# First GEMM of a top-k MoE layer as seven block products over a pair of hidden blocks and a pair of batches

## The edit

Expert 0 keeps the plain first GEMM. For experts 1 to 7 the first GEMM of a pair of hidden blocks (2 blocks of 128 units, called a pair) and of both batches is one 2 by 2 block product: the width in halves, the pair, and the two batches. It is computed in Winograd's form of Strassen's scheme: seven block products in place of eight, each of 2 blocks of the width by 3 matmuls. Four sums of weight blocks (S1 to S4, VectorE) and four sums of token blocks (T1 to T4, VectorE) are made in fp32 and split like the others; the products are added up partly in PSUM and partly by VectorE (U2, U3, C22, C21, C12). The hidden units of batch 0 go on to the second GEMM at once, those of batch 1 are kept in SBUF (hid1), and their second GEMM is done after that of batch 0, with the blocks in reverse. Both batches' tokens of the next expert are turned into operands during that second part. Split weights are no longer kept for the expert: w1 has a ring of two pairs, w2 one of four blocks, so 12 of 16 blocks of w2 are loaded and split twice for experts 1 to 7, and all of w1 and w2 twice for expert 0. The sum of the gate parts and the move of the rows to where the scatter reads them is done by GpSimd (promote_pool). The core of the diff:

```diff
-        weights = keep("weights", [P, KF, 4, D], F32R)
-        W1_HIGH, W1_LOW, W2_HIGH, W2_LOW = range(4)
-        hf = keep("hf", [P, 2, CAP], F32)
-        hh = keep("hh", [P, 2, CAP], F32R)
-        hl = keep("hl", [P, 2, CAP], F32R)
...
+        whl = keep("whl", [P, 2, 2, 14, P], F32R)
+        w2hl = keep("w2hl", [P, 4, 2, D], F32R)
+        HIGH, LOW = range(2)
+        xo = keep("xo", [P, 2, 7, 2, CAP], F32R)
+        mix = keep("mix", [P, 3 * CAP], F32)
+        hid0 = overlay("hid0", [P, 4, CAP], F32)
+        hid0_low = keep("hid0_low", [P, 4, CAP], F32R)
+        hh = keep("hh", [P, 4, CAP], F32R)
+        wsum = keep("wsum", [P, 8, P], F32)
 
...
+        A11, A12, A22, S1, S2, S3, S4 = range(7)
+        B11, B21, B22, T1, T2, T3, T4 = range(7)
+        NP = KF // 2
+        COMBINED = 5
+        U2_IS, U3_IS, C22_IS, C21_IS, C12_IS = range(1, COMBINED + 1)
+        P1_IS, P6_IS, P5_IS, P7_IS, P2_IS, P4_IS, P3_IS = range(1, 8)
+        V, U2, U3 = (mix[:, i * CAP:(i + 1) * CAP] for i in range(3))
+        SUMS, B12_COPY = mix[:, 0:2 * CAP], mix[:, 2 * CAP:2 * CAP + 2 * P]
+        SLOTS_AT = {1: 0, 3: 1}
+        GATHER_AT = {2: 0, 4: 1}
+        TOKENS_AT = {1: 0, 4: 1, 7: 2, 10: 3}
+        PROMOTE_AT = 12
+        RUN_ON = 2
...
+        def w1_sums_dve(dve, e, p):
+            n = pairs_before(e, p)
+            dve.wait_ge(*w1_landed(e, 0, p))
+            if not (isinstance(e, int) and e == 1 and p == 0):
+                dve.wait_ge(w1_low, pair_no(e, 0, p))
+            a11, a12 = raw1[:, p % 2, 0:2, 0:P], raw1[:, p % 2, 2:4, 0:P]
+            a21, a22 = raw1[:, p % 2, 0:2, P:2 * P], raw1[:, p % 2, 2:4, P:2 * P]
+            s1, s2, s3, s4 = (wsum[:, 2 * i:2 * i + 2, :] for i in range(4))
+            dve.tensor_tensor(s1, a21, a22, ALU.add).then_inc(w1_sums, 1)
+            dve.tensor_tensor(s3, a11, a21, ALU.subtract)
+            dve.wait_ge(w1_sums, n * 3 + 1)
+            dve.tensor_tensor(s2, s1, a11, ALU.subtract).then_inc(w1_sums, 1)
+            dve.wait_ge(w1_sums, n * 3 + 2)
+            dve.tensor_tensor(s4, a12, s2, ALU.subtract).then_inc(w1_sums, 1)
...
+        def w1_low_pool(pool, e, b, p):
+            high, low = whl[:, p % 2, HIGH, :, :].bitcast(F32), whl[:, p % 2, LOW, :, :]
+            pool.wait_ge(w1_high, pair_no(e, b, p) + 1)
+            if is_plain(e):
+                for half in range(2):
+                    last = pool.tensor_tensor(low[:, 4 * half:4 * half + 4, :].rearrange("p i f -> p (i f)"),
+                                              raw1[:, p % 2, 2 * half:2 * half + 2, :].rearrange("p k f -> p (k f)"),
+                                              high[:, 4 * half:4 * half + 4, :].rearrange("p i f -> p (i f)"),
+                                              ALU.subtract)
+                last.then_inc(w1_low, 1)
+            else:
+                pool.tensor_tensor(low[:, 2 * A11:2 * A11 + 4, :], raw1[:, p % 2, :, 0:P],
+                                   high[:, 2 * A11:2 * A11 + 4, :], ALU.subtract)
+                pool.tensor_tensor(low[:, 2 * A22:2 * A22 + 2, :], raw1[:, p % 2, 2:4, P:2 * P],
+                                   high[:, 2 * A22:2 * A22 + 2, :], ALU.subtract)
+                pool.wait_ge(w1_sum_high, pairs_before(e, p) + 1)
+                pool.tensor_tensor(low[:, 2 * S1:2 * S1 + 4, :], wsum[:, 0:4, :], high[:, 2 * S1:2 * S1 + 4, :],
+                                   ALU.subtract)
+                pool.tensor_tensor(low[:, 2 * S3:2 * S3 + 4, :], wsum[:, 4:8, :], high[:, 2 * S3:2 * S3 + 4, :],
+                                   ALU.subtract).then_inc(w1_low, 1)
...
+        def product(pe, bk, p, w, x, adds=False):
+            for k in range(2):
+                for part, xpart in ((HIGH, HIGH), (HIGH, LOW), (LOW, HIGH)):
+                    last = pe.matmul(bk[:, :], whl[:, p % 2, part, 2 * w + k, :], xo[:, xpart, x, k, :],
+                                     start=(not adds and k == 0 and part == HIGH and xpart == HIGH),
+                                     stop=(k == 1 and part == LOW), skip_group_check=adds)
+            last.then_inc(product_done, 1)
...
+        def products_pe(pe, e, p):
+            n = pairs_before(e, p)
+            very_first = isinstance(e, int) and e == 1 and p == 0
+            pe.wait_ge(w1_low, pair_no(e, 0, p) + 1)
+            if p == 0:
+                pe.wait_ge(xo_split, e * NC)
+            if very_first:
+                pe.wait_ge(h_act, 2 * KF - 1)
+            else:
+                pe.wait_ge(c11_act, n)
+            product(pe, BANK_A, p, A11, B11)
+            if very_first:
+                pe.wait_ge(h_act, 2 * KF)
+            else:
+                pe.wait_ge(combined, n * COMBINED - COMBINED + C21_IS)
+            product(pe, BANK_B, p, S2, T2)
+            if not very_first:
+                pe.wait_ge(combined, n * COMBINED)
+            product(pe, BANK_D, p, S1, T1)
+            for at, b in SLOTS_AT.items():
+                if p == at + 2 and not (isinstance(e, int) and e + 1 == E):
+                    pe.wait_ge(slots_got, e * 2 + 2 + b + 1)
+            product(pe, BANK_G, p, S3, T3)
+            pe.wait_ge(p1_copied, n + 1)
+            product(pe, BANK_A, p, A12, B21, adds=True)
+            pe.wait_ge(combined, n * COMBINED + U2_IS)
+            product(pe, BANK_B, p, A22, T4)
+            pe.wait_ge(combined, n * COMBINED + C22_IS)
+            product(pe, BANK_D, p, S4, B22, adds=True)
...
+        def hidden_act(act, e, p):
+            n = pairs_before(e, p)
+            f0, f1 = 2 * p, 2 * p + 1
+            act.wait_ge(product_done, n * 7 + P2_IS)
+            act.wait_ge(y_sum, step_no(e, 0, f0) - 3)
+            act.activation(hid0[:, f0 % 4, :], BANK_A[:, :], ACT.Gelu).then_inc(c11_act, 1)
+            act.wait_ge(c11_act, n + 1)
+            act.activation(hh[:, f0 % 4, :], hid0[:, f0 % 4, :], ACT.Copy).then_inc(h_high, 1)
+            act.wait_ge(combined, n * COMBINED + C22_IS)
+            act.activation(hid1[:, f1, :], hid1[:, f1, :], ACT.Gelu).then_inc(c22_act, 1)
+            act.wait_ge(combined, n * COMBINED + C21_IS)
+            act.activation(hid0[:, f1 % 4, :], hid0[:, f1 % 4, :], ACT.Gelu).then_inc(c21_act, 1)
+            act.wait_ge(c21_act, n + 1)
+            act.wait_ge(y_sum, step_no(e, 0, f1) - 3)
+            act.activation(hh[:, f1 % 4, :], hid0[:, f1 % 4, :], ACT.Copy).then_inc(h_high, 1)
+            act.wait_ge(combined, n * COMBINED + C12_IS)
+            act.activation(hid1[:, f0, :], hid1[:, f0, :], ACT.Gelu).then_inc(c12_act, 1)
...
+        def combine_dve(dve, e, p):
+            n = pairs_before(e, p)
+            f0, f1 = 2 * p, 2 * p + 1
+            dve.wait_ge(product_done, n * 7 + P6_IS)
+            dve.wait_ge(p1_copied, n + 1)
+            dve.tensor_tensor(U2, BANK_B[:, :], V, ALU.add).then_inc(combined, 1)
+            dve.wait_ge(product_done, n * 7 + P7_IS)
+            dve.wait_ge(combined, n * COMBINED + U2_IS)
+            dve.tensor_tensor(U3, BANK_G[:, :], U2, ALU.add).then_inc(combined, 1)
+            dve.wait_ge(combined, n * COMBINED + U3_IS)
+            dve.tensor_tensor(hid1[:, f1, :], BANK_D[:, :], U3, ALU.add).then_inc(combined, 1)
+            dve.wait_ge(product_done, n * 7 + P4_IS)
+            dve.wait_ge(y_sum, step_no(e, 0, f1) - 3)
+            dve.tensor_tensor(hid0[:, f1 % 4, :], BANK_B[:, :], U3, ALU.add).then_inc(combined, 1)
+            split_first_dve(dve, e, f0)
+            dve.wait_ge(product_done, n * 7 + P3_IS)
+            dve.tensor_tensor(hid1[:, f0, :], BANK_D[:, :], U2, ALU.add).then_inc(combined, 1)
+            split_first_dve(dve, e, f1)
...
+        def high_second_act(act, e, s):
+            f = block_of(e, 1, s)
+            act.wait_ge(c22_act if f % 2 else c12_act, pairs_before(e, f // 2) + 1)
+            act.wait_ge(y_sum, step_no(e, 1, s) - 3)
+            act.activation(hh[:, s % 4, :], hid1[:, f, :], ACT.Copy).then_inc(h_high, 1)
...
+        def split_second_dve(dve, e, s):
+            f = block_of(e, 1, s)
+            dve.wait_ge(h_high, step_no(e, 1, s) + 1)
+            dve.tensor_tensor(hid1_low[:, f, :], hid1[:, f, :], hh[:, s % 4, :].bitcast(F32), ALU.subtract)\
+               .then_inc(h_split, 1)
...
+        def operands_high_act(act, e, c):
+            zero, one = operand_banks(e, c)
+            act.wait_ge(xo_turned, e * NC - NC + c + 1)
+            act.activation(B12_COPY, one[:, 0:2 * P], ACT.Copy)
+            act.activation(columns(HIGH, B11, B21 + 1, c), zero[:, :].rearrange("p (k t) -> p k t", k=KD), ACT.Copy)
+            act.activation(columns(HIGH, B22, B22 + 1, c), one[:, 2 * P:4 * P].rearrange("p (k t) -> p k t", k=2),
+                           ACT.Copy).then_inc(xo_high, 1)
...
+        def operands_mix_dve(dve, e, c):
+            zero, one = operand_banks(e, c)
+            no = e * NC - NC + c
+            t1, t2, t3, t4 = (SUMS[:, i * 2 * P:(i + 1) * 2 * P] for i in range(4))
+            dve.wait_ge(xo_high, no + 1)
```

(209 more changed lines are left out.)

581 lines of the change are left out of this document (359 added, 222 removed).

## The program it belongs to

```python
def ffn(x, gate_w, w1, w2):          # x (2, 2048, 512), w1 (8, 512, 2048), w2 (8, 2048, 512)
    scores = jnp.einsum('ntd,ed->nte', x, gate_w)
    probs = jax.nn.softmax(scores, axis=-1)
    g, m = jax.lax.top_k(probs.transpose(0, 2, 1), 512)
    xin = x[batch_idx, m]
    h = jnp.einsum('nekd,edf->nekf', xin, w1)
    h = jax.nn.gelu(h, approximate=False)
    h = jnp.einsum('nekf,efd->nekd', h, w2)
    return jnp.zeros_like(x).at[batch_idx, m].add(g[..., None] * h)
x = x + jnp.tanh(g_xattn[0]) * xattn(layernorm(x), ctx, mask, ...)
x = x + jnp.tanh(g_ffn[0]) * ffn(layernorm(x), gate_w, w1, w2)
```

## Where the time went without the edit

| | before |
|---|---|
| median of 3 runs | 1648.33 us (1648.24 to 1652.52) |
| the profiled execution: its time, its span | 1650.06 us, 1648.3 us |
| TensorE matmul busy | 1577.9 us, 96% |
| VectorE busy | 785.9 us, 48% |
| ScalarE busy | 399.7 us, 24% |
| GpSimd busy | 463.6 us, 28% |
| mean granted clock of TensorE | 0.985 |
| DMA | 132.39 MB, 80 GB/s |

### Profiler output for the unedited kernel

One profiled execution on the slowest core, in us unless ns is written; L12 is line 12 of the kernel. 1 busy time (PEld: TensorE's weight loads), 2 busy tenths in 40 slices (PEclk: granted clock), 3 DMA queues, 4 the chain that ended last, 5 costly groups with the idle time before them and its releaser, 6 DMA issues.

```text
span 1648.3 us, 21121 instructions
## 1 busy us (share of the span) xinstructions
PE 1577.9 (96%) x7489; PEld 1273.7 (77%) x7489; DVE 785.9 (48%) x1271; ACT 399.7 (24%) x819; POOL 463.6 (28%) x381
## 2 busy tenths in 40 slices
PE   6887599999999999999999999999999999999997
PEld 6454477888888888888888888888888888888885
DVE  1378797564235533554346523554256434553221
ACT  1784222222113311222123211231122212221111
POOL 1266422334014401333034301341033302430101
PEclk9998799999999999999999999999999999999998
DMA  6175433334023410334033402342043402330202
GB/s 221 52 247 188 153 89 90 71 114 107 16 37 112 115 44 8 94 113 91 0 65 113 102 25 25 110 111 60 0 102 102 102 0 51 119 85 26 26 1 26
DMA packets 116577, 132.39 MB, mean 80 GB/s; under 512 B 6714, under 2 KB 73286, under 8 KB 116533
## 3 DMA queue, kind: packets, MB, share of 16 engines
q1 hardware_dynamic: 102133, 98.24, 18.7%
q0 software_dynamic: 14400, 33.56, 11.2%
HBM read 98.23 MB, written 33.55 MB: 80 GB/s over the span
## 4 chain that ended last, share of the span: by engine, by line
PE 86%; DVE 7%; issue 3%; ACT 2%; POOL 1%; DMA 1%; POOLq 0%; SPq 0%; DVEq 0%; ACTq 0%
PE bank L970 40%; PE bank L950 40%; PE bank L995 2%; PE bank L512 1%; DVE hl L1060 1%; PE bank L530 1%; DVE atleast L833 1%; PE bank L360 1%; DVE st L751 1%; DVE weights L1118 1%; DVE hh L1058 1%; DVE y L1084 0%; DMA ctx_raw<-in_ctx 0%; PE bank L382 0%; ACT xT L580 0%
## 5 line engine op out<-in xcount | busy, mean ns | idle before, releaser
L950 PE MATMUL bank<-xTh,weights 128*128 128x512 f32 x2048 | 674.2, 390 | 1.4 <-DVE xTl L1051 1.4
L970 PE MATMUL bank<-weights,hh 128*128 128x512 f32 x2048 | 640.0, 394 | 2.2 <-DVE y L1084 1.9
L1058 DVE CAST hh<-hf 128x512 fp32r<-128x512 f32 x256 | 112.3, 439 | 721.0 <-ACT hf L1068 716.2
L950 PEld LDWEIGHTS bank<-xTh,weights 128*128 128x128 f32 x2048 | 385.8, 188 | 82.1 <-DVE xTl L1051 1.8
L970 PEld LDWEIGHTS bank<-weights,hh 128*128 128x128 f32 x2048 | 377.8, 188 | 79.8 <-issue 5.3
L1068 ACT ACTIVATE hf<-bank 128x512 f32<-128x512 f32 x256 | 153.1, 598 | 1139.6 <-PE bank L950 1137.0
L970 PE MATMUL bank<-weights,hl 128*128 128x512 f32 x1024 | 399.4, 390 | 0.0
L950 PE MATMUL bank<-xTl,weights 128*128 128x512 f32 x1024 | 399.4, 390 | 0.0
L1102 POOL TENSOR_TENSOR weights<-raw,weights 128x512 fp32r<-128x512 f32 x128 | 214.8, 1680 | 436.1 <-ACT weights L1094 436.1
L1146 POOL DMA_INDIRECT layer_out<-y,slot_row x64 | 102.3, 1598 | 543.8 <-ACT y L1082 527.2
L970 PEld LDWEIGHTS bank<-weights,hl 128*128 128x128 f32 x1024 | 192.1, 188 | 41.3
(11 more groups left out here) (179 smaller groups left out, 710.1 us busy)
## 6 DMA issues: line engine op xcount, KB each, us to landing
raw<-in_L_ffn_w SPq DMA_DIRECT2D x256, 256.0 KB, 2.9
x_s<-in_x SPq DMA_DIRECT2D x8, 1024.0 KB, 7.0
layer_out<-x SPq DMA_DIRECT2D x8, 1024.0 KB, 9.0
xn_rows<-xn SPq DMA_DIRECT2D x8, 1024.0 KB, 4.9
raw_k<-in_L_xattn_Wk SPq DMA_DIRECT2D x1, 1024.0 KB, 5.6
raw_q<-in_L_xattn_Wq SPq DMA_DIRECT2D x1, 1024.0 KB, 12.2
raw_v<-in_L_xattn_Wv SPq DMA_DIRECT2D x1, 1024.0 KB, 14.3
raw_o<-in_L_xattn_Wo SPq DMA_DIRECT2D x1, 1024.0 KB, 14.7
```

What stands on the lines that cost most here:

```text
L950: last = pe.matmul(H_BANKS[f % 2][:, :], weights[:, f, part, k * P:(k + 1) * P], xpart[:, b, k, :], start=(k == 0 and part == W1_HIGH and ...
L970: last = pe.matmul(Y_BANKS[c][:, :], hpart[:, f % 2, c * P:(c + 1) * P], weights[:, f, part, :], start=(f == 0 and hpart is hh and part == ...
L1058: dve.tensor_copy(hh[:, f % 2, :], hf[:, f % 2, :]).then_inc(h_high, 1)
```

## A guess before measuring

TensorE was taken to bound the kernel: 336 fewer matmuls save 76.1 us, giving 1572 us if it stayed full. Adding 10 to 15 us of short waits and 2 us for expert 0 gave 1586 us, between 1573 and 1618.

## Measured

Run time went down by 4.1%.

| | before | after |
|---|---|---|
| median | 1650.14 us (1648.24 to 1652.52, 4 runs) | 1582.87 us (1577.82 to 1585.47, 4 runs) |
| ratio after to before | | 0.9592, 95% interval 0.9577 to 0.9608 |
| profiled execution: span | 1648.3 us | 1583.0 us |
| matmuls | 7489 | 7153 |
| VectorE, ScalarE, GpSimd busy | 48%, 24%, 28% | 64%, 47%, 36% |

The account below looks back on a forecast made before the run.

Parts of the forecast that it names:

- 6 of 48 matmuls in 56 pairs: First GEMM, experts 1 to 7: 42 matmuls in place of 48 per pair, 336 fewer, 76.1 us saved.
- VectorE at 8 to 12 us in the 15 us of a pair: First part of an expert: VectorE's combinations, splits and sums fit beside a pair's 66 matmuls of 15.0 us.
- GpSimd's part of w1: First part of an expert: GpSimd's w1 work grows to 1792 columns, 6 us of a pair's 15.
- The chain of three additions of VectorE (U2, U3, C22): In each pair the last product waits for these three combinations, with only about 1 us to spare.
- short waits in experts 1 to 7: 10 to 15 us added, mostly around token operands and where slot work delays the combinations.
- 2 us for expert 0: 2 us added because expert 0 now reloads its weights.
- the token steps: Second part of an expert: four steps making token operands, VectorE work nearly as long as the steps that cover it.
- The case for the other side: Combinations at GpSimd's contended price, 1.3 us per pair, token steps overrunning 2 us each: about 1700 us; chance of slower 0.05.
- the 0.693 us: VectorE's 128x512 subtraction was said to take 0.693 us alone and 1.684 us in rows overlapping GpSimd's.

## Afterwards

### Why the prediction was right, and which of its terms was mis-sized

The forecast was 1586 us, between 1573 and 1618; the kernel takes 1582.87.

**The main cause.** The kernel is faster because TensorE, which was full in the MoE stage (80.00 of 80 us), has 336 matmuls fewer and stays full. The forecast took this as 6 of 48 matmuls in 56 pairs at 0.226 us from start to start, 76.1 us. With one of the seven products computed twice, so that a pair has 48 matmuls in the new order, the kernel took 1660.49 us, 77.6 us more than the changed kernel and 10 us more than the kernel before. 7.7 us of that are four pauses that this run alone has; without them it took 1337.8 us from the end of expert 0's batch 0 to the last group, where the kernel before took 1339.3, so that the order, the rings and the second GEMM put off brought 1.5 us at most. In the changed kernel, TensorE is idle for 0.33 us in the 980 us from 520 us on.

**What was added and did not show.** The forecast had VectorE at 8 to 12 us in the 15 us of a pair, and this held: 9.0 to 11.8 us in the pairs of experts 2 to 6 that take 15 us, and 654 (67%) over those 980 us. GpSimd's part of w1, put at 6 us of the 15, takes 5.0 (1.48, 0.92 and two times 1.29). The chain of three additions of VectorE (U2, U3, C22) was said to have about 1 us to spare before the last product. It has 1.0 us: with one addition of 0.69 us more ahead of U3 in each pair the kernel took 1579.10 us, no more than without; with one of 1.76 us it took 1628.49 us, and experts 1 to 7 were 44.9 us longer, 0.80 for each of 56 pairs.

**The term that was mis-sized.** I added 10 to 15 us for short waits in experts 1 to 7, mostly at the token operands and where slot work delays the combinations, and 2 us for expert 0. The sum, 12 to 17 us, is near the 10 that were lost, but its parts were wrong, one too large and one too small, and it is luck that they nearly cancel. Expert 0's batch 1 and experts 1 to 7 together gave back 75.1 of 76.1 us: about 1 us lost in place of 10 to 15. Batch 0 of expert 0 lost 9.4 us in the profiled execution, where 2 were put down for the expert. I had asked of each dense step whether VectorE's work came near TensorE's time; the question to ask was by how much the last operation that TensorE needs ends early, and at the token operands it still ended before its turn, as the 0.33 us show: the 980 us hold the token steps of five experts.

In expert 0 the reload was costed as work, where it sits in a chain. TensorE waits there for rounds of the choice on VectorE, and VectorE's queue has the low part of w2, behind ScalarE's share, ahead of each round. The ring takes w1 by pairs, so every second step has the ScalarE and GpSimd work of two: the rounds went from 6.23 us each to 7.83 and 5.6 in turn, and the short one can't make up for the long one, as TensorE's own work fills it. The ten rounds' counts were 58.6 us apart before and 65.5 in three runs with this stage as changed. With the pair of w1 cut in halves, one for each step, they were 59.1 us apart, and the kernel took 1576.45 us: the unequal steps are the cause of 6.4 of the 9.4 us. It is not the amount of w1, which that run splits just as often. With w2's high part put ahead of w1's on ScalarE, and nothing else changed, they were 64.5 us apart, as the operations of the choice then ran beside GpSimd in place of w2's. The rest of the 9.4 is 0.5 us that the halves don't give back (59.1 against 58.6), 1.3 us by which the profiled execution came late to the first count, which moves by some us from run to run, and 1.6 us by which its counts were further apart (67.1) than in the three other runs, less 0.4 us that it gained after the last count. The 1.6 us lie in one round, from 249.14 to 256.29 us: after a wait of 2.05 us for the count, TensorE's matmuls start 0.43 us apart for 3 us, in place of 0.227. The granted clock was 0.82 in 244 to 252 us, part of the time at the lower of its two levels of 1.2 and 2.4 GHz, where it was 1.00 in the three other runs.

**The case for the other side.** I had feared that the combinations would run at the price that GpSimd's presence sets (1.684 us in place of 0.693), 1.3 us in each of 56 pairs. It did not come about: the five combinations read one operand from PSUM, and all 56 of U2 took 0.676 to 0.692 us, though 46 of them ran beside a subtraction of GpSimd (in one pair U2 from 1007.15, GpSimd from 1007.41 to 1008.70 us). The sums of w1, with both operands in SBUF, did slow down, 0.41 us at the least and 1.51 us beside GpSimd. The Trainium skill states this on the page "SBUF — State Buffer", in the section "Who interferes with whom": a VectorE instruction with at most one SBUF input, outside its two-port modes, does not contend with GpSimd, and one with two SBUF inputs contends with a GpSimd instruction that reads SBUF. The trace agrees, with 0.692 us for the first kind and 1.51 in place of 0.41 for the second. By that rule this rival should have had no more than the token steps to stand on.

I had also misread the 0.693 us as the time of a subtraction alone. Timeline of the kernel before:

```profile
905.33 0.69 DVE L1060 TENSOR_TENSOR hl<-hf,hh 128x512 fp32r<-128x512 f32 x1
...
905.44 1.73 POOL L1102 TENSOR_TENSOR weights<-raw,weights 128x512 fp32r<-128x512 f32 x1 [3.71 <-ACT weights L1094]
...
905.94 1.78 DVE L1118 TENSOR_TENSOR weights<-raw,weights 128x512 fp32r<-128x512 f32 x1
```

All three have both operands in SBUF. L1060 starts 0.11 us ahead of GpSimd and keeps its 0.69 us, GpSimd takes 1.73 where a subtraction of this size takes 1.29 with none of VectorE's beside it (in the changed kernel), and L1118, which starts while GpSimd runs, takes 1.78. Of L1060, 101 started ahead of the GpSimd subtraction that they overlapped and took 0.69 us; the 8 that started behind it took 1.66 to 1.70. So the price also goes by which of the two starts first.

### What to carry to other kernels

Where one engine is full, count what the change takes from that engine, at the time from start to start, and then ask of each new chain on the others how long before its turn the last result is ready: 1.0 us of room made 0.69 us free and 1.76 us cost 0.80, 56 times over. Look for the stage with another limit: here the first expert, where a chain on VectorE sets the pace, lost 9 us to a change that was aimed at the seven others. Work that is batched in twos to fill a ring makes unequal steps, and a chain that is paced step by step pays for the long one and gets nothing back in the short one.

### What the runs showed that was not expected

- Whether a VectorE operation is slowed by a GpSimd subtraction went by two things. One is where its operands are: 0.69 us at each of the 46 U2 additions, with a PSUM operand, that ran beside one; with both operands in SBUF 128x896 took 2.08 us in place of 1.09, 128x512 up to 1.78 (and once 3.65, with three of GpSimd's beside it) in place of 0.68, 128x256 up to 1.51 in place of 0.41. The other is which starts first: 101 subtractions with both operands in SBUF that started ahead of GpSimd's kept 0.69 us, and GpSimd paid.
- Moving an operation out of GpSimd's way only handed the price on to the next with two SBUF operands (1 us gained of the 4 to 7 expected); what helped was to cut ScalarE's and GpSimd's work of the long step in halves.
- With the third product doubled, TensorE paused four times for about 2 us, three matmuls into the first product of experts 3 to 6, 181 to 182 us apart, an expert's time (the first from 745.50 to 747.64 us), with nothing in the profile that it waited for; the changed kernel has one such pause of 0.3 us. They come where the loop over experts 2 to 6 starts its body again, and at each of them the trace has a load of 16 KB on an instruction queue (744.86 to 746.27 us at the first). The changed kernel has such loads at the same place (736.48 to 737.51 us) and no pause there. What makes the pauses was not tried and stays open.
